# A gated linear recurrence and a mixture-of-experts block: another order of the recurrence on VectorE, the last tile in chunks, one more x tile, and first loads in pieces

## The edit

- In every tile VectorE multiplies the input with gain x sin (`cross`) before it forms gain x cos, which needs `cos`; and it splits the next x tile (`xt_lo`) before it stores the carry.
- The last tile is rotated, scanned and rotated back in chunks: chunks 0 and 1 are rotated forward, chunk 0 is finished, then come the residual sums of tile 14, chunk 1, and chunks 2 and 3 one after the other.
- The first x1 tile of the second block is treated as a 17th x tile: ScalarE makes its statistics and normalises it in the step of tile 14, TensorE transposes it inside the projection of tile 15, and VectorE splits it after tile 14. VectorE's, GpSimd's and TensorE's separate passes over it are gone.
- The first rows come in four loads, `ident` next, and the first half of w_in in four loads, each with its own semaphore; VectorE, not ScalarE, makes the high halves of that half. TensorE's transposes wait for `ident` alone.

```diff
@@ sync
-            sp_.dma_start(x_in, tile_of(x_rows, 0)).then_inc(xin_loaded, 16)
-            sp_.dma_start(h[:]..., d["w_in"]...).then_inc(win_loaded, 16)
+            for j in range(G):
+                sp_.dma_start(x_in[:, j], tile_of(x_rows, 0)[:, j]).then_inc(x0_loaded[j], 16)
+            sp_.dma_start(ident[:], d["ident"]).then_inc(ident_loaded, 16)
+            hw = h[:].rearrange("p a c t -> p (a c t)").rearrange("p (k n) -> p k n", k=KC)
+            for kc in range(KC):
+                sp_.dma_start(hw[:, kc, 0:DH // 2], d["w_in"][:, kc, 0:DH // 2]).then_inc(win0_loaded[kc], 16)
+            sp_.dma_start(hw[:, :, DH // 2:], d["w_in"][:, :, DH // 2:]).then_inc(win_loaded, 16)
...
-            step(NT - 2)
             sp_.wait_ge(xn_done, G * NT)
             sp_.wait_ge(x1_stored, 16 * (NT // 2))
             sp_.dma_start(x_in, ffn_rows(d["x1"], 0, 0)).then_inc(shared.x1_loaded[0], 16)
+            step(NT - 2)
@@ gpsimd
-                if not (isinstance(t, int) and t >= NT - 2):
+                if not last(t):
                     scale_x(t + 2)
...
-            scales(x_mv[:], x_sc[:], shared.x_small, 0, shared.x_small)
...
-            for j in range(G):
-                pool.tensor_scalar(xn[:, j], x_in[:, j], x_sc[:, 0, j:j + 1], x_sc[:, 1, j:j + 1],
-                                   ALU.mult, ALU.add).then_inc(shared.xn_done, 1)
@@ tensor
+            def ffn_transposes():
+                for j in range(G):
+                    pe.wait_ge(shared.xn_done, j + 1)
+                    pe.wait_ge(x1_ready, G * (LAST - 2) + j + 1)
+                    for c in range(KC):
+                        mm = pe.transpose(psum[:, OUT0 + j, c * P:(c + 1) * P], xn[:, j, c * P:(c + 1) * P],
+                                          ident[:])
+                    mm.then_inc(shared.transposed, 1)
...
                     if r == TRANSPOSES_AFTER and not last(t):
                         transposes(t + 1)
+                    elif r == TRANSPOSES_AFTER:
+                        ffn_transposes()
...
                         pe.wait_ge(xt_lo_done, G * (t + 2) + j + 1)
+                    else:
+                        pe.wait_ge(shared.xt_lo_done, j + 1)
...
-            pe.wait_ge(consts_loaded, 16 * 8)
+            pe.wait_ge(ident_loaded, 16)
             transposes(0)
-            pe.wait_ge(win_hi_done, KC)
-            pe.wait_ge(win_lo_done, KC)
             project_and_gates(0)
@@ scalar
             normalise(0)
-            act.wait_ge(win_loaded, 16)
-            win_high(0)
...
-                if not (isinstance(t, int) and t >= NT - 2):
+                if not last(t):
                     x_statistics(t + 2)
...
-                if not (isinstance(t, int) and t >= NT - 2):
+                if not last(t):
                     normalise(t + 2)
@@ vector
+            for kc in range(KC):
+                dve.wait_ge(win0_loaded[kc], 16)
+                dve.tensor_copy(win_hi[:, kc, 0:DH // 2], hw[:, kc, 0:DH // 2]).then_inc(win0_hi_done, 1)
             win_low(0)
...
-            def rotate_products(t):
+            def gain_sin(t):
                 dve.wait_ge(gain_done, t + 1)
                 dve.wait_ge(sin_done, len(PARTS) * (t + 1))
                 dve.tensor_tensor(turns[:], gain[:], sin[:], ALU.mult).then_inc(gsin_done, 1)
+                dve.wait_ge(gsin_done, t + 1)
+                wait(dve, h_done, 2 * t)
+            def gain_cos(t):
                 dve.wait_ge(cos_done, t + 1)
                 dve.tensor_tensor(frac[:], gain[:], cos[:], ALU.mult).then_inc(gcos_done, 1)
-                dve.wait_ge(gsin_done, t + 1)
-                wait(dve, h_done, 2 * t)
+            def rotate_products(t):
                 dve.tensor_tensor(halves(cross), halves(xh), both(turns), ALU.mult).then_inc(cross_done, 1)
+                gain_cos(t)
...
@@ recur_last
-                for j in range(G):
-                    y_add(t - 1, j)
...
+                def rotate(c):
+                    dve.tensor_tensor(cross[:, :, c], xh[:, :, c], pair(turns, c), ALU.mult).then_inc(cross_done, 1)
+                def forward(c):
+                    dve.wait_ge(cross_done, t + c + 1)
+                    dve.tensor_tensor(xh[:, :, c], xh[:, :, c], pair(frac, c), ALU.mult).then_inc(fwd_mul_done, 1)
+                    dve.wait_ge(fwd_mul_done, t + c + 1)
+                    dve.tensor_tensor(cross[:, 1, c], xh[:, 0, c], cross[:, 1, c], ALU.add).then_inc(fwd_done, 1)
+                    dve.tensor_tensor(cross[:, 0, c], xh[:, 1, c], cross[:, 0, c], ALU.subtract).then_inc(fwd_done, 1)
...
+                rotate(0)
+                rotate(1)
+                gain_cos(t)
+                dve.wait_ge(gcos_done, t + 1)
+                forward(0)
+                forward(1)
+                dve.wait_ge(out_done, G * t)
+                dve.wait_ge(carry_done, t + 1)
+                dve.wait_ge(mag_done, KC * (t + 1))
+                scans(0)
+                back(0)
+                for j in range(G):
+                    y_add(t - 1, j)
+                scans(1)
+                back(1)
+                for c in (2, 3):
+                    rotate(c)
+                    forward(c)
+                    scans(c)
+                    back(c)
@@ step of VectorE
-                rotate_products(t)
+                gain_sin(t)
                 if last(t):
                     recur_last()
                 else:
+                    rotate_products(t)
                     recur(t)
-                if not (isinstance(t, int) and t >= NT - 2):
+                if isinstance(t, int) and t == NT - 2:
+                    ffn_xt_low()
+                elif not last(t):
                     xt_low(t + 2, range(G))
-                if isinstance(t, int) and t == NT - 2:
-                    ffn_statistics()
+                if not last(t):
+                    keep_last(t)
```

More of the change, by code:

```diff
@@ L216, in phase_a @@
         win_loaded = sem("win_loaded")
+        ident_loaded = sem("ident_loaded")
+        win0_hi_done = sem("win0_hi_done")
+        x0_loaded = [sem(f"x0_loaded{j}") for j in range(G)]
+        win0_loaded = [sem(f"win0_loaded{k}") for k in range(KC)]
         wout_loaded = sem("wout_loaded")
@@ L304, in out_bank @@
             return psum[:, shared.last_out_banks[j] if last(t) else OUT0 + j, :]
-        FFN_BANKS = (2, 3, 4, 5)
         def first(t):
@@ L312, in last, with beyond @@
             return isinstance(t, int) and t == LAST
+        def beyond(t):
+            return isinstance(t, int) and t == NT
         block = ctx.enter_context(nc.Block())
@@ L317, in _ @@
         def _(sp_):
-            sp_.dma_start(x_in, tile_of(x_rows, 0)).then_inc(xin_loaded, 16)
-            sp_.dma_start(h[:].rearrange("p a c t -> p (a c t)"),
-                          d["w_in"].rearrange("p k n -> p (k n)")).then_inc(win_loaded, 16)
+            for j in range(G):
[5 more added lines that the diff above has]
+            sp_.dma_start(hw[:, :, DH // 2:], d["w_in"][:, :, DH // 2:]).then_inc(win_loaded, 16)
             for dst, src in ((b_in, "b_in"), (b_gate, "b_gate"), (a_real, "a_real"), (a_imag, "a_imag"),
-                             (ident, "ident"), (bout_raw, "b_out"), (low_row, "low_row")):
+                             (bout_raw, "b_out"), (low_row, "low_row")):
                 sp_.dma_start(dst[:], d[src]).then_inc(consts_loaded, 16)
@@ L428, in _ @@
             step(LAST)
-            pool.wait_ge(shared.x_stats, G)
-            pool.wait_ge(xn_done, G * NT)
-            scales(x_mv[:], x_sc[:], shared.x_small, 0, shared.x_small)
-            pool.wait_ge(shared.x_small, 4)
-            pool.wait_ge(transposed, G * NT)
-            for j in range(G):
-                pool.tensor_scalar(xn[:, j], x_in[:, j], x_sc[:, 0, j:j + 1], x_sc[:, 1, j:j + 1],
-                                   ALU.mult, ALU.add).then_inc(shared.xn_done, 1)
         @block.tensor
@@ L476, in project_and_gates @@
                             w_lo = win_lo[:, kc, n * P:(n + 1) * P]
+                            if first(t) and n == 0:
+                                pe.wait_ge(win_lo_done, kc + 1)
                             if first(t) and n == KC and kc == 0:
-                                pe.wait_ge(win_hi_done, 2 * KC)
+                                pe.wait_ge(win_hi_done, KC)
                                 pe.wait_ge(win_lo_done, 2 * KC)
@@ L485, in project_and_gates @@
                         pe.wait_ge(xh_done, HC * t + (ORDER.index(n) + 1))
+                        if first(t) and n == 0:
+                            pe.wait_ge(consts_loaded, 16 * 7)
                         pe.matmul(bank, wgate[:, n], xh[:, n // KC, n % KC],
@@ L559, in normalise @@
             def normalise(t):
+                done = shared.xn_done if beyond(t) else xn_done
                 for j in range(G):
@@ L568, in normalise @@
                     act.activation(xn[:, j], x_in[:, j], ACT.Identity, bias=x_sc[:, 1, j:j + 1],
```

(58 more changed lines are left out.)

## What the kernel has to compute

```python
# x: (4, 2048, 512); D_HID = 1024, D_INNER = 512
def attn(x):
    xh = x @ w_in + b_in                                  # 512 -> 1024
    gate_x = sigmoid(block_diagonal(xh, w_gx, b_gx))      # 8 blocks, 128 -> 64
    gate_a = sigmoid(block_diagonal(xh, w_ga, b_ga))
    log_a = -8.0 * gate_a * softplus(a_real_param)
    a = exp(complex(log_a, a_imag_param * gate_a))
    xc = gate_x * complex(xh[..., :512], xh[..., 512:])
    xc = sqrt(maximum(1 - exp(2 * log_a), 1e-6)) * xc
    h = scan(h[s] = a[s] * h[s-1] + xc[s])                # along the sequence, complex
    return concat([h.real, h.imag]) @ w_out + b_out       # 1024 -> 512

x = x + layernorm(attn(layernorm(x)))
x = x + layernorm(ffn(layernorm(x)))   # one shared gated expert and top-2 of 8 experts
```

## Where the time went without the edit

| what | us |
|---|---|
| median of 3 runs | 2807.77 (2804.84 to 2808.44) |
| profiled execution | 2806.85, span 2805.1, clock 0.990 |
| TensorE busy (PE) | 2742.3, 98% of the span |
| VectorE busy (DVE) | 1522.5, 54% |
| ScalarE busy (ACT) | 1297.0, 46% |
| PE, DVE, ACT busy in 0 to 30 us | 14.26, 18.19, 11.97 |
| PE, DVE, ACT busy in 200 to 1000 us (loop over tiles) | 784.18, 770.48, 642.84 |
| PE busy and granted clock, 970 to 980 us | 0.64, 0.67 |
| PE busy and granted clock, 980 to 990 us | 6.24, 0.50 |
| PE busy and granted clock, 990 to 1000 us | 10.00, 0.81 |
| one chunk of the last tile on VectorE (two scans, rotation back) | 989.08 to 995.15 |
| VectorE: last centring of a piece of weights starts, four of them taking 1.68 | 1014.76 |
| second block's first matmul | 1020.75 |

### One profiled run, no edit

One profiled execution on the slowest core, in us unless ns is written; L12 is line 12 of the kernel. 1 busy time (PEld: TensorE's weight loads), 2 busy tenths in 40 slices (PEclk: granted clock), 3 DMA queues, 4 the chain that ended last, 5 costly groups with the idle time before them and its releaser, 6 DMA issues.

```text
span 2805.1 us, 29564 instructions
## 1 busy us (share of the span) xinstructions
PE 2742.3 (98%) x11072; PEld 2046.3 (73%) x11072; DVE 1522.5 (54%) x1646; ACT 1297.0 (46%) x2072; POOL 222.3 (8%) x316
## 2 busy tenths in 40 slices
PE   6899999999999899999999999999999999999999
PEld 4466555666555557888888888888888888888887
DVE  6999999999999975242242233233323223224222
ACT  7878888878888633231332322322223223123132
POOL 0110000100000100010000100100101001001000
PEclk9999999999999999999999999999999999999999
DMA  3011211112110141110101100100010010011000
GB/s 129 16 46 60 74 45 45 45 45 81 53 45 31 66 143 58 57 35 3 49 12 34 46 16 34 46 16 34 16 46 34 1 61 34 1 57 34 5 16 16
DMA packets 59252, 117.99 MB, mean 42 GB/s; under 512 B 4102, under 2 KB 4230, under 8 KB 58888
## 3 DMA queue, kind: packets, MB, share of 16 engines
q1 hardware_dynamic: 59144, 116.51, 12.1%
HBM read 82.95 MB, written 33.55 MB: 42 GB/s over the span
## 4 chain that ended last, share of the span: by engine, by line
PE 63%; DVE 0%; issue 0%; ACT 0%; POOL 0%; POOLq 0%; DVEq 0%; ACTq 0%
PE psum L1273 12%; PE psum L1274 12%; PE psum L1275 12%; PE psum L1325 8%; PE psum L1327 8%; PE psum L1326 8%; PE psum L1267 1%; DVE w_lo L1470 0%; DVE rows L1521 0%; ACT w_hi L1378 0%; POOL y_sc L1240 0%; DVE y_bn L135 0%; DVE rows L1513 0%; DVE psum L1509 0%; ACT psum L1395 0%
## 5 line engine op out<-in xcount | busy, mean ns | idle before, releaser
L1486 DVE TENSOR_TENSOR hid_lo<-psum,hid_hi 128x512 fp32r<-128x512 f32 x256 | 177.1, 692 | 530.3 <-ACT hid_hi L1412 530.3
L1479 DVE SCALAR_TENSOR_TENSOR psum<-psum,b_s,xn 128x512 f32<-128x512 f32 x128 | 97.2, 759 | 631.5 <-PE psum L1275 630.2
L506 PE MATMUL psum<-wout,h 128*128 128x512 f32 x960 | 422.4, 595 | 5.2 <-DVE xt_lo L757 5.0
L1273 PE MATMUL psum<-xt_hi,sw_hi 128*128 128x512 f32 x1024 | 398.3, 389 | 0.0
L1274 PE MATMUL psum<-xt_lo,sw_hi 128*128 128x512 f32 x1024 | 398.3, 389 | 0.0
L1275 PE MATMUL psum<-xt_hi,sw_lo 128*128 128x512 f32 x1024 | 398.3, 389 | 0.0
L506 PEld LDWEIGHTS psum<-wout,h 128*128 128x128 f32 x960 | 181.6, 190 | 229.0 <-issue 220.0
L1412 ACT ACTIVATE hid_hi<-psum 128x512 fp32r<-128x512 f32 x256 | 153.3, 599 | 364.0 <-DVE psum L1479 359.8
L1386 ACT ACTIVATE xn<-psum,b_s 128x512 f32<-128x512 f32 x128 | 88.2, 689 | 423.9 <-PE psum L1275 423.8
L480 PE MATMUL psum<-xt_hi,w_hi 128*128 128x512 f32 x512 | 234.6, 458 | 12.6 <-DVE xt_lo L757 9.9
L1395 ACT ACTIVATE psum<-psum,b_r 128x512 f32<-128x512 f32 x128 | 84.7, 661 | 327.3 <-PE psum L1275 327.1
(11 more groups left out here) (171 smaller groups left out, 4691.0 us busy)
## 6 DMA issues: line engine op xcount, KB each, us to landing
rows<-in_x SPq DMA_DIRECT2D x32, 1024.0 KB, 5.5
stage<-in_w SPq DMA_DIRECT2D x72, 256.0 KB, 3.4
x_rows<-rows SPq DMA_DIRECT2D x16, 1024.0 KB, 4.3
rows<-x_rows SPq DMA_DIRECT2D x16, 1024.0 KB, 5.4
out_rows<-rows SPq DMA_DIRECT2D x15, 1024.0 KB, 4.2
stage<-in_sw SPq DMA_DIRECT2D x24, 256.0 KB, 3.3
b_ex<-in_b_r SPq DMA_DIRECT2D x9, 256.0 KB, 5.6
h<-in_w_in SPq DMA_DIRECT2D x1, 2048.0 KB, 10.1
```

What stands on the lines that cost most here:

```text
L506: mm = pe.matmul(bank, h[:, k // KC, k % KC, j * P:(j + 1) * P], wout[:, k], start=(k == 0 and not bias_first), stop=(k == HC - 1 and bias ...
L1273: pe.matmul(bank, w_hi[:, kc, at], xt_hi[:, kc], start=(kc == 0), stop=False)
L1486: dve.tensor_tensor(hid_lo[:, k % 2], bank, hid_hi[:, k % 2].bitcast(F32), ALU.subtract).then_inc(hid_lo_done, 1)
```

## Expected

Bounds: loads and halves of w_in and x at the start, nearly always busy TensorE in the loop, VectorE's chunks at the end. Gains 4.5 + 1.5 + 2 + 3.5 - 1 = 10.5 us give 2797.3 us, range 2792 to 2803.

## On the chip

The kernel needs nearly the same time, 0.48% less.

The changed kernel takes 2793.4 us (median of 4 runs, 2792.2 to 2795.5) against 2807.64 us (4 runs, 2804.84 to 2808.44): 14.2 us less, ratio 0.9952 with a 95% interval of 0.994 to 0.9964. The profiled execution took 2793.24 us, its span 2791.5 us, at a clock of 0.994.

What follows compares the result with a forecast made beforehand.

Steps and rivals of the forecast that it cites:

- the start: At the kernel's start: loads in pieces, ident and w_in halves freed, bring the first projection to 14.8 us, gaining 4.5 us.
- the cos wait of tile 0: In the first tile, where TensorE follows VectorE, removing VectorE's wait for cos gives 1.5 us more.
- the loop: In the loop, cross before the cos product and xt_lo before the carry give back at most 2.5 us, say 2.
- the last tile in chunks: Last projection: first chunk 10.6 us earlier, some 3.5 us stay; 1 taken off for lower clock after gaps.
- The extra x tile: Before the last tile: the next x tile's transposes move ahead, so tile 14 ends near 972.5 us instead of 970.25.
- Slower, at 2813 us: Last projection: gaps between chunks keep clock at half, 64 passes at 0.86 us; slower by over 0.2%, chance 0.04.

## Looking back

### Why the prediction was right, and where it was not

The prediction gave 2797.3 us with a range of 2792 to 2803, in the sum 4.5 us for the start, 1.5 for the cos wait of tile 0, 2 for the loop, 3.5 less 1 for the last tile in chunks. The time is 2793.4 us: in the range and on the side forecast, but 14.2 us gained instead of 10.5. The start was set 0.9 us too high, the other three terms too low, and one of them was put to the wrong part of the change.

**The main cause: two parts of the change carry all of the gain, VectorE's order (the input times the sine gain before the product that waits for cos, the split of the next x tile before the carry) and the first loads in pieces.** With the last tile's chunks and the extra x tile both put back, and only these two parts left, the kernel takes 2792.0 us, as little as with everything (2793.4). With VectorE's order put back in tiles 0 to 14 it takes 2799.5 us, 6.1 more; with the start put back 2798.0, 4.6 more. By subtraction 3.5 us of the 14.2 remain, and the traces put as much into the last tile. There the timeline of the kernel with only these two parts, beside that of the kernel before, shows 32.4 us from VectorE's `gain` product to the first chunk of `h` instead of 33.9, which is the 1.47 us that VectorE waited for cos, and 29.3 us from the start of the last projection to the second block instead of 31.5, because its passes run at nearly full clock from the start, where the kernel before had a granted clock of 0.50 from 989 to 993 us. No run shows which part of the change these 2.2 us of clock follow from, if any.

**The start, 4.5 us: the chain right, the size 0.9 us too high, the match by luck.** The chain went as told (statistics 1.4 us earlier, `ident` no longer behind the gate weights, ScalarE free for `xt_hi`), but the first projection was put at 14.8 us and starts at 15.84, 3.6 us earlier than before. With the first loads put back alone TensorE's first output projection comes 3.6 us later, and so does everything up to the last tile: the 13 tiles from tile 2 to tile 15 take 770.56 us with either start. That kernel takes 4.6 us more in all, as if the 4.5 were right, but 0.9 of it came at the barrier behind the last tile, where VectorE waited 1.97 us for a piece of weights (second block 4.5 us later), and nothing shows that this follows from the start.

**The cos wait of tile 0, 1.5 us: the mechanism was right, the size half of the true one.** TensorE does follow VectorE there, and with the cos product alone put back its first output projection starts 1.55 us later. But the sixteen passes behind the wait take 8.82 us instead of 7.13, so VectorE's `gain` product of tile 2 comes 3.3 us later. The same two lengths stand in the kernel before and in the changed kernel:

```profile
109.17 8.82 PE L506 MATMUL psum<-wout,h 128*128 128x512 f32 x16 [2.45 <-DVE xt_lo L757]
```

```profile
103.40 7.13 PE L523 MATMUL psum<-wout,h 128*128 128x512 f32 x16
```

The kernel before shows the clock in two window rows, around its wait of 2.45 us at 106.7 us, and the changed kernel, which has no wait there, in a third (busy time and instructions of PE, PEld, DVE, ACT and POOL, then the granted clock, the DMA share and GB/s):

```profile
109.00:113.00 4.00, 3.83 (x5) 1.58 (x6) 4.00 (x7) 3.89 (x6) 0.00 (x0) 0.59 0.00 0
113.00:117.00 4.00, 4.00 (x11) 1.78 (x10) 3.97 (x5) 3.07 (x3) 0.00 (x0) 0.98 0.00 0
```

```profile
103.00:107.00 4.00, 3.99 (x10) 1.70 (x10) 4.00 (x7) 3.92 (x8) 0.00 (x0) 1.00 0.00 0
```

A granted clock of 0.59 over 4 us is mostly the lower level, 1.2 GHz, behind a wait in which TensorE did nothing; at 1.00 it is 2.4 GHz. So the late cosine cost its own 1.55 us and 1.7 us of clock behind it, and the new order gives back both; the prediction had no term for the second. The Trainium skill, "TensorE: Matmul & The Clock Gate", section "HAM oscillation — how this bites in real kernels", says that a wait between groups of matmuls can throttle the array, so that the next group begins at the low clock. The trace agrees here, with 8.82 us against 7.13 for the same sixteen passes, behind a wait of 2.45 us; but not every wait of this size had that effect, as told at the end.

**The loop, at most 2.5 us, said 2: too small.** The bound was read from the wait rows of the kernel before, 2.5 us in seven waits for `xt_lo`. The step that failed is the upper bound. With the old order put back, the 13 tiles from tile 2 to tile 15 (from VectorE's `gain` product in the one to that in the other) take 773.95 us against 770.56, 3.4 us more, at 3.2 us of waits between 200 and 900 us. What the kernel before lost there was partly hidden in the comparison, because the changed kernel's loop has a set of transposes more: before and after differ by 2.2 us, and the set costs 1.2 us, as the loop takes 769.41 us when the x tile is handled apart. Each of these is from one execution. Both halves of the order are needed: with the cos product alone put back the 13 tiles lose 1.3 us, nearly all in one wait of 1.1 us at tile 13; the other 2.1 us belong, by subtraction, to the split behind the carry. The 7.8 us that VectorE spent waiting for cos in the loop before were indeed no measure of the gain.

**The last tile in chunks, 3.5 us less 1: wrong in its cause.** The step was that a first chunk 10.6 us earlier lets TensorE start earlier and that 3.5 us of it stay. As a timetable of the changed kernel it held: counted from VectorE's `gain` product of tile 15, it had the last chunk at 51.8 us, TensorE's end at 58.8 and VectorE's last centring at 60.8, and these came at 51.5, 58.7 and 60.5; the first chunk came at 22.5 us, in the kernel before at 33.9. The gain to the second block's start is 4.6 us. But it is not the chunks' gain. With the old order in that tile alone put back, the first chunk is ready at 31.4 us, TensorE then runs through without a wait, and the second block starts at 61.8 us against 60.9; the kernel takes 2794.5 us, 1.1 more and inside the runs' spread. Four things eat the early start. TensorE does not use the first chunk when it is ready, at 968.2 us, but waits until 970.95 for VectorE's residual sums of tile 14. Each further chunk takes VectorE 10.1 us (scans at 970.72, 980.77 and 990.84 us) against 7 us of TensorE. VectorE itself ends 4.5 us later, counted as above, and TensorE idles 2.2 us at the barrier in front of the second block, where with the old order it idles 1.2. And the second block's first passes then run at the low clock, where they do not in the kernel with the old order:

```profile
1007.00:1011.00 4.00, 4.00 (x13) 3.10 (x12) 3.83 (x7) 1.63 (x4) 0.76 (x1) 0.57 0.66 200
```

```profile
1008.00:1012.00 4.00, 3.88 (x17) 3.24 (x18) 3.27 (x6) 2.99 (x5) 1.20 (x2) 1.00 0.63 184
```

The first row is the changed kernel, the second the one with the last tile in the old order. Its second block starts 0.9 us later, but its first pass with `hid` comes 68.2 us after that `gain` product, in the changed kernel 69.0; the two spans are 0.2 us apart. The prediction had seen VectorE's end near the barrier and the risk of a lower clock after the gaps, but placed the loss of clock inside the last projection alone.

**The extra x tile: no measurable gain.** The prediction charged it with some 2 us by which tile 14 ends later, and gave it no credit of its own; tile 14 ends 1.2 us later, counted from the `gain` product of tile 15. With the x tile handled apart the kernel takes 0.3 us more, which is nothing measurable. It is a balance: its transposes stood in a stretch in which TensorE waits for the last tile anyway (7.4 us idle before them) and in the changed kernel stand in a full one (1.2 us of the loop); handled apart, VectorE's split of it (2.47 us) comes after the last chunk, and the second block starts 2.5 us later, counted from that `gain` product; but in that execution its first passes ran at full clock and made up 1.6 us against the changed kernel.

**Slower, at 2813 us:** this did not come. TensorE was throttled only at the head of the last projection: granted clock 0.66 from 970 to 980 us and 1.00 in the next two stretches of 10 us, so the gaps of VectorE's pace (the longest 1.6 us) did not keep it low. The mechanism does exist: in the kernel with the x tile apart TensorE waited 2.6 us for the last chunk, and the sixteen passes behind took 8.83 us instead of 7.13.

What stays open: whether and why the kernel with only start and order is faster than the whole change, by 1.4 us in the medians and 0.8 in the spans. The runs overlap by 0.3 us (2791.0 to 2792.5 and 2792.2 to 2795.5), and against the kernel before measured beside each the difference is 0.4 us. The traces give it 0.3 us before tile 2, 1.6 us up to tile 15, then 1.1 lost up to the second block; the first two of these are as large as the spread of the first loads and the set of transposes, and no run separates them further.

### What to carry to other kernels

Read what an engine's wait costs together with the clock of the matmuls behind it: here an input 1.55 us late was worth 3.3 us, and moving one product of VectorE in front of the wait for ScalarE's cosine, and one split in front of an unimportant copy, gave more than all rebuilding of the last tile. Before a stage is cut into chunks to feed another engine earlier, add up when the feeding engine itself ends, because behind the stage stood a barrier, and an early start was given back there. When several parts land in one change, put each back alone and also together; here two parts that each cost about nothing to remove cost nothing to remove together either.

### What the runs showed of the hardware that was not expected

TensorE's clock did not follow the length of the idle time alone. The first projection of tile 0 begins after the same idle time of 1.41 us in the changed kernel and in the one with the cosine product put back, whose first loads are the same; its first passes begin 0.23 us apart in the one and 0.43 in the other. Behind the barrier the second block began at the low clock after 2.22 us of idle in the changed kernel and after 3.12 us with the start put back (its passes begin 0.43 us apart until 1016.7), but at full clock after 3.29 us with the x tile handled apart and after 2.15 us with the old order in tiles 0 to 14:

```profile
1008.16 0.47 PE L1346 MATMUL psum<-xt_hi,w_hi 128*128 128x512 f32 x1 [3.29 <-PEq L158]
1008.47 0.39 PE L1347 MATMUL psum<-xt_lo,w_hi 128*128 128x512 f32 x1
```

These two rows are of the kernel with the x tile apart. The passes behind them begin 0.23 us apart, and up to its first pass with `hid` the block took 6.45 us here and 8.04 in the changed kernel. A price of clock is therefore known only after the run, with some 1.6 us of spread on a start like this one.

GpSimd and VectorE slow each other. With GpSimd's four normalisations beside VectorE's four scans (the kernel with chunks and x tile both put back) they took 7.87 and 5.50 us; with GpSimd idle the four scans took 4.80 us (old order in the last tile, ScalarE normalising), and beside VectorE's residual sums, which read PSUM, GpSimd's four normalisations took 3.04 us (chunks in place, x tile apart). The Trainium skill, "SBUF — State Buffer", section "SBUF: two separate sides", says that these two engines share a pair of ports, and that a VectorE instruction with two inputs in SBUF and a GpSimd instruction that reads SBUF take it in turns, the one holding it to its end while the other waits. The trace agrees in that both lose beside the scans, whose two inputs `mag` and `cross` lie in SBUF, and that GpSimd took less than half as long beside the residual sums.
